# First attention: the values of a key tile in one run of sixteen instructions, behind eight scores and eight maxima

## The edit

After the fourth score of a key tile, the values of the first query half of the key tile before came, and after the eighth those of the second half. Now no value instruction stands behind the fourth, and both halves stand behind the eighth. Every instruction is kept, with its operands and its waits; only TensorE's order is another.

```diff
--- before
+++ after
@@ -1171,8 +1171,9 @@
                             score_unit(it, u, kt, i)
                         elif nxt:
                             score_unit(*later(it, u, 1), 0, i)
-                        if i % HG == HG - 1:
-                            value_unit(it, u, kt - 1, i // HG)
+                        if i == 2 * HG - 1:
+                            for half in range(2):
+                                value_unit(it, u, kt - 1, half)
                 for half in range(2):
                     out_turn(it, u, half)
             attention_bodies(pe, body)
```

## What the kernel has to compute

```python
B, N, C = x.shape            # 4, 1024, 128
H = NUM_HEADS                # 16
D = C // H                   # 8
...
q, k, v = (qkv[0] * scale, qkv[1], qkv[2])
attn = jnp.einsum('bhnd,bhmd->bhnm', q, k)
attn = jax.nn.softmax(attn, axis=-1)
out = jnp.einsum('bhnm,bhmd->bhnd', attn, v)
```

## The kernel as it stood

| | |
|---|---|
| time, median of 3 (lowest to highest) | 2287.59 us (2284.46 to 2291.09) |
| the profiled execution: its own time, its span | 2292.84 us, 2291.0 us |
| granted TensorE clock, mean of the span | 0.907 of full speed |
| busy over the span: PE, DVE, ACT, POOL | 83%, 70%, 55%, 38% |
| maxima on VectorE (L1467) | 1024 instructions, 634.9 us |
| plain scores on TensorE (L1100) | 1024 instructions |
| scores on TensorE (L1118) | 1024 instructions |
| values on TensorE (L1131) | 2048 instructions in the trace |
| exponentials on ScalarE (L815) | 1024 instructions, 534.6 us |

### Its profile

One profiled execution on the slowest core, in us unless ns is written; L12 is line 12 of the kernel. 1 busy time (PEld: TensorE's weight loads), 2 busy tenths in 40 slices (PEclk: granted clock), 3 DMA queues, 4 the chain that ended last, 5 costly groups with the idle time before them and its releaser, 6 DMA issues.

```text
span 2291.0 us, 43790 instructions
## 1 busy us (share of the span) xinstructions
PE 1892.4 (83%) x13280; PEld 1010.8 (44%) x13280; DVE 1604.1 (70%) x3494; ACT 1259.7 (55%) x3166; POOL 868.2 (38%) x710
## 2 busy tenths in 40 slices
PE   4999899899899999826994784889987879898793
PEld 2122222222222222625883552666665546666562
DVE  4988788688688882423565657888874558888566
ACT  2066567576567678513553433677762357777431
POOL 9400000000000000375553325889880069898412
PEclk8589899899899999757997996999998989999897
DMA  4533222222222321312221003111110001111000
GB/s 110 141 49 61 49 46 46 47 46 46 47 46 56 64 41 25 110 48 57 61 60 55 28 1 97 29 27 27 27 29 1 0 19 29 27 32 28 15 0 37
DMA packets 102120, 100.99 MB, mean 44 GB/s; under 512 B 14800, under 2 KB 74960, under 8 KB 101520
## 3 DMA queue, kind: packets, MB, share of 16 engines
q1 hardware_dynamic: 95200, 85.24, 17.4%
q0 software_dynamic: 4352, 8.95, 1.1%
q10 hardware_dynamic: 2400, 4.72, 0.6%
HBM read 43.10 MB, written 38.86 MB: 36 GB/s over the span
## 4 chain that ended last, share of the span: by engine, by line
PE 52%; POOL 14%; DVE 14%; issue 9%; ACT 8%; DMA 1%; DVEq 1%; SPq 0%; POOLq 0%; ACTq 0%
PE PS L1131 11%; PE PS L1100 10%; PE PS L1118 9%; POOL rqk L753 4%; DVE mx L1467 4%; POOL qkr L759 3%; PE PS L1249 3%; PE PS L1428 3%; POOL xbuf L694 3%; PE PS L1257 3%; POOL qkr L765 2%; ACT pbuf L996 2%; PE PS L1436 2%; PE PS L1363 2%; PE PS L1377 2%
## 5 line engine op out<-in xcount | busy, mean ns | idle before, releaser
L815 ACT ACTIVATE probs<-PS 128x512 f32<-128x512 f32 x1024 | 534.6, 603 | 323.0 <-PE PS L1118 305.4
L1467 DVE TENSOR_REDUCE mx<-PS 128x1 f32<-128x512 f32 x1024 | 634.9, 683 | 100.5 <-PE PS L1100 100.4
L1100 PE MATMUL PS<-kst,qst 96*128 96x512 bf16 x1024 | 418.5, 411 | 50.4 <-DVE mx L1467 25.2
L1118 PE MATMUL PS<-qst,kst 99*128 99x512 bf16 x1024 | 390.6, 389 | 5.7 <-ACT probs L815 5.7
L697 POOL COPY xs<-target 128x64 uint32<-128x64 uint32 x1 | 0.3, 298 | 838.6 <-DVEq L1522 838.6
L1131 PE MATMUL PS<-probs,vaug 128*32 128x512 f32 x2048 | 277.8, 615 | 0.1
L1100 PEld LDWEIGHTS PS<-kst,qst 96*128 96x128 bf16 x1024 | 101.6, 99 | 390.7 <-DVE mx L1467 286.1
L996 ACT ACTIVATE pbuf<-PS,nb 128x128 f32<-128x128 f32 x512 | 183.1, 387 | 66.2 <-DVE nb L1794 66.2
L753 POOL TENSOR_TENSOR rqk<-rin,neghalf 128x16 f32<-128x16 f32 x64 | 208.0, 3250 | 5.4
L1340 PE MATMUL PS<-wl,hs 128*128 128x512 f32 x384 | 188.0, 627 | 9.2 <-DVE prod L1782 5.0
L765 POOL TENSOR_TENSOR qkr<-qkr,rqk 128x512 f32<-128x512 f32 x128 | 156.1, 1240 | 11.4 <-POOL qkr L759 11.4
(11 more groups left out here) (243 smaller groups left out, 3303.3 us busy)
## 6 DMA issues: line engine op xcount, KB each, us to landing
xbuf<-zeros SPq DMA_DIRECT2D x32, 645.0 KB, 8.4
veven<-vodd SPq DMA_DIRECT2D x129, 128.0 KB, 2.3
qst<-parts_dram SPq DMA_DIRECT2D x144, 64.0 KB
kst<-parts_dram SPq DMA_DIRECT2D x144, 64.0 KB
xt<-xbuf SPq DMA_DIRECT2D x72, 64.5 KB
parts_dram<-parts ACTq DMA_DIRECT2D x6, 768.0 KB, 9.8
wpk<-in_moe_w SPq DMA_DIRECT2D x16, 256.0 KB, 4.8
yg<-ybuf SPq DMA_DIRECT2D x16, 256.0 KB, 3.3
```

What stands on the lines that cost most here:

```text
L815: act.activation(probs[:, kt % 2, i // 2, i % 2 * 512:i % 2 * 512 + 512], PS[:, score_bank(u, kt, i), :], ACT.Exp).then_inc(exp_done, 1)
L1100: pe.matmul(PS[:, bank, :], qst[0:ZROWS, u, h, qt * P:(qt + 1) * P], kst[0:ZROWS, u, h, half * 512:half * 512 + 512], start=True, stop=True)\
L1118: pe.matmul(PS[:, score_bank(u, kt, i), :], kst[0:SROWS, u, h, kt * P:(kt + 1) * P], qst[0:SROWS, u, h, 512 * half:512 * half + 512], star ...
L1467: dve.tensor_reduce(mx[:, i // 2, i % 2:i % 2 + 1], PS[:, bank, :], AX.X, ALU.max)\
```

## Expected

TensorE was taken to set the steady pace at 5.70 us a key tile, with VectorE holding up the merged plain scores. +42, -9 and -4 sum to +29 us; predicted 2315 us, 2293 to 2336, slower by over 0.3% at 0.87.

## Measured

New time over old: 1.0118, so slower.

The kernel takes 2314.28 us (2309.75 to 2316.24), against 2287.88 us (2284.46 to 2291.09) for the kernel before on the same chip: 26.4 us slower, a ratio of 1.0118 with a 95% interval of 1.0095 to 1.0141. The profiled execution has a span of 2310.7 us, at a mean clock of 0.911.

What follows compares the result with a forecast made beforehand.

Steps and rivals of the forecast that it cites:

- the key tiles with plain scores: Steady loop: key tile goes from 5.70 to 6.03 to 6.18 us, some 0.40 more; 106 x 0.40 = +42 us.
- The hold-up by VectorE: Run of eight plain scores through three banks: VectorE takes 0.62 us each, so the eighth starts at 3.65 us, not about 3.1.
- the near end: Sixteen values behind the eighth score: forecast to take 1.85 to 2.0 us.
- the 1.5 that would have made the kernel faster: Other side: second half's values overlap the first's, sixteen near 1.5 us, group ends and splits hidden; about 2275 us; faster at 0.06.
- the 106 that the forecast counted: Of 116 key tiles with plain scores, those left without about 10 at clock 0.50; each some 0.40 us slower.
- The wait behind the split of the maxima: TensorE's 0.60 us wait behind the split falls into VectorE's new slack: 15 x 0.6 = -9 us.
- key tiles without plain scores: Counted among 22 key tiles without VectorE's limit, which gain about 0.2 us each, -4 us together.
- Where the clock is low, TensorE covers VectorE: Behind the loop's edge, about 10 key tiles with plain scores run at clock 0.50, TensorE slow enough to cover VectorE.

## Review

### Why the prediction was right

The main cause of the measured +26.4 us: with no values between them, eight scores of a kind outrun the three PSUM banks that they are written to, and TensorE then goes at the pace of the engine that empties these banks: VectorE for the plain scores, from which the maxima are taken, and ScalarE for the scores proper. A key tile with plain scores went from 5.69 to 5.96 us. What shows the cause: when VectorE's maxima were cut to half the columns, the same change of order made the kernel 18.3 us faster (2243.82 to 2225.55 us) rather than slower, and the key tile went from 5.69 to 5.51 us. When the values were put behind the sixth and the eighth score, so that no values were merged, the kernel was still about 20 us slower than the kernel before (ratio 1.0089), with a key tile of 5.88 us. No run changed the number of banks.

Forecast was 2315 us, between 2293 and 2336; measured were 2314.28. The mechanism held: the forecast said that eight plain scores in a row would run ahead of VectorE. That the time came out within 1 us is luck, as errors in the terms set each other off. The forecast added 42 us for the key tiles with plain scores, took off 9 for a wait that would be hidden and 4 for the other key tiles, and had 29 (with the 2287.59 us before that makes 2316.6, and it said 2315). By the traces the same three terms are about +29, -9 and +4.5 us, some 24 in all.

- **The hold-up by VectorE was right in kind and about 0.1 us too large.** The eighth plain score was forecast 3.65 us behind the first and starts 3.56 behind. The forecast divided a block of four reductions by four (2.48 / 4 = 0.62) and counted four such steps. In a row the starts are closer, as the last record overhangs: one record is 0.69 us, eight in a row are 4.88, so starts are (4.88 - 0.69) / 7 = 0.60 apart. The rest of its working holds: 0.42 us up to VectorE's first start, four steps of 0.60, and 0.74 from the start of a reduction to the score that takes its bank make the 3.56. The Trainium skill, in "VectorE: DVE Perf Modes", section "The DRAIN you can't avoid", says that the next operation waits until the pipeline is empty, and that one which is not held starts earlier. The 0.09 us by which the records overlap here agree with the second.
- **The values were at the near end.** Sixteen values in one run took 1.86 us, of the forecast 1.85 to 2.0, and not the 1.5 that would have made the kernel faster. So a key tile took 5.96 us, just below the forecast 6.03 to 6.18, and grew by 0.27 us and not 0.40; over the 106 that the forecast counted that is 29 us, not 42.
- **The wait behind the split of the maxima was mostly hidden, as said.** Once a group, VectorE works up the group's maxima in six short instructions, and TensorE waits for it. Before, the half key tile with the split took 3.61 us, 0.76 more than its neighbours; after, a key tile with it takes 6.14 us, 0.18 more than 5.96 (524.18 to 530.32). That gives back 0.58 us a group, where 0.6 had been forecast: 9 us over 15 groups.
- **The step that failed: key tiles without plain scores.** The forecast let 22 key tiles gain 0.2 us each: 12 without plain scores and about 10 at the low clock. The twelve are in the last two groups, and the last of them has values only. The eleven others lost 0.43 us each (4.79 to 5.22), because ScalarE holds scores up in their three banks just as VectorE holds the plain ones; the twelve cost 4.5 us together, with the sign turned. The forecast had looked at one of the two rings only. With exponentials of half the columns in the last groups, the last group fell from 39.97 to 32.76 us, while a group with plain scores kept its 50.18.
- **Where the clock is low, TensorE covers VectorE**, as forecast. Behind the first edge of the hardware loop (a turn of three groups ends there) the granted clock of the kernel after is at its lower level, 0.50 to 0.51 from 282 to 290 us. There most plain scores start 0.85 us apart (286.56, 287.41, 288.26), slower than VectorE's 0.60, and by the end of the run VectorE waits 0.16 us for each. What these stretches cost or gave can't be read: the three groups in which they lie changed by -1.15, +0.29 and -0.06 us, against +1.7 for the ordinary ones, but two traces with the same loop differ in them by up to 3.6 us.

The profile's own balance, in the order first group's end, ten ordinary groups, three behind the loop's edge, last two: 0.85 + 16.96 - 0.92 + 5.57 = 22.46 us by the end of the first attention. The rest of the program, which the change doesn't touch, took 1360 us in the trace before and 1358 in the one after, so the two spans differ by 19.7 us. The measured medians differ by 26.4 us, with 22 to 32 inside the interval; the executions of one kernel lie up to 6.6 us apart, and no trace explains the 4 us between 22.46 and 26.4.

The Trainium skill, "Perfetto Trace Analysis", section "Matmul Optimizations", advises to run matmuls back to back in batches, for the sake of the engine's power scaling. In the steady stretch the granted clock was 1.00 both before and after, so there was nothing of that kind to win. Apart from the clock, the merged values gained 0.14 us a key tile (1.86 us against 2.00), and what the order did to the scores outweighed it.

### What to carry to other kernels

A ring is a set of buffers that one engine fills in turn and another, its consumer, empties. Where the filling engine works in program order, instructions that don't use the ring are the pause in which the consumer catches up. So the length of a run against the ring's depth matters as well as the average loads. Before merging anything, compute the start of the run's last member as first release + (run - depth - 1) releases at the consumer's pace, and do it for every ring that the run goes through. In the kernel after this gives 1.16 + 4 x 0.60 = 3.56 us for the plain scores and 1.08 + 4 x 0.49 = 3.04 for the scores of the last groups, and both are what the trace shows; with another depth it was not tried. VectorE was busy 4.88 us of 5.96, so its average load alone would have said that there was room. If the consumer can be made quicker than the producer, the same merging turns into a gain, as it did here with maxima over half the columns (VectorE then needs 0.33 us for one, where TensorE delivers one each 0.44).

### What the runs showed of the hardware that was not expected

- Reductions of 128 x 512 float32 out of PSUM have records of 0.69 us but start 0.60 us apart in a row. At 256 columns, where VectorE sets the pace, they start 0.33 us apart (31 in 10.34 us). Eight among the steady scores took 3.48 us, but that was TensorE's pace. A block's length divided by its count is too large for short blocks.
- Four value instructions side by side in the four column groups (eight in the trace) take 1.00 us up to the next matmul's start; twice four without a break take 1.86, so the second four add only 0.86.
- Exponentials of 128 x 512 out of PSUM start 0.49 us apart in a row (eight in 4.03 us), those of 128 x 256 0.29 us apart (eight in 2.39): half the columns cost more than half the time, so even the shorter form held up TensorE's scores, which start 0.22 us apart when free.
